# Narrow-head attention: a new order of the pipeline's steps, a deeper lead, and the mask and the value bias moved

### What does this kernel compute?

```python
q = x @ Wq.T + bq; k = context @ Wk.T + bk; v = context @ Wv.T + bv      # layer 2
scores = einsum('bhtd,bhcd->bhtc', q, k) / sqrt(d)
out = einsum('bhtc,bhcd->bhtd', softmax(scores), v)                      # then @ Wo + bo
...
K_all = einsum('nd,edk->enk', kf, Wk_b); Kf = K_all[buckets, rows]       # layer 3: 8 buckets, V alike
attend = (query_times[:, :, None] - key_times[:, None, :] < 0) | padding
scores = where(attend, scores, NEG_INF)
```

### What does the change do?

Each engine's step lists its work in a new order, and the lead grows from two tiles to five: the input is loaded and normalised five tiles ahead, turned four ahead, projected three ahead, scored two ahead. The scores of tile n+2 stand in front of the turning of tile n+1's probabilities. The value product has a PSUM bank apart from the projections, and there are four value buffers in place of two. In layer 3 the mask (now bf16) is multiplied by an identity into the scores' PSUM; the value bias of layer 2 goes through the output weights into the output bias once, and ScalarE copies the values out in both layers. The loop body has four steps and runs twice; before, it had two and ran seven times.

```diff
     def steps(eng, own, step):
-        def static(n):
-            step(n, n % 2, [0 <= n + k < NT for k in range(3)] + [0 <= n - 1 < NT])
+
+        def one(n, u, inside):
+            step(n, u, {k: inside or 0 <= n + k < NT for k in range(-BEHIND, AHEAD + 1)})
             if own:
                 own.restart()
-        for n in range(-2, 2):
-            static(n)
-        with eng.Fori(1, NT // 2 - 1) as i:
-            for u in range(2):
-                step(2 * i + u, u, [True] * 4)
-                if own:
-                    own.restart()
-        for n in range(NT - 2, NT + 1):
-            static(n)
+        first, last = 2, NT - AHEAD - 1
+        rounds = (last - first + 1) // 4
+        for n in range(-AHEAD, first):
+            one(n, n % 4, False)
+        with eng.Fori(0, rounds) as i:
+            for k in range(4):
+                one(4 * i + first + k, (first + k) % 4, True)
+        for n in range(first + 4 * rounds, NT + BEHIND):
+            one(n, n % 4, False)
 
...
     def pe(p):
+        def values(t, u):
+            p.wait_ge(ev["pT"].sem, ev["pT"].base + t + 1)
+            p.wait_ge(ev["kept2"].sem, ev["kept2"].base + t + 1)
+            if some(t):
+                p.wait_ge(ev["o_scaled"].sem, ev["o_scaled"].base + t)
+            for c in range(8):
+                for b in range(2):
+                    ins = p.matmul(heads[64 * b:64 * b + 64, c, 0:18], m.PT8[:, c, 64 * b:64 * b + 64],
+                                   v_block(u, b, c), start=True, stop=True, tile_position=(0, 64 * b))
+            ins.then_inc(ev["pv"].sem, 1)
+
+        def output(t):
+            p.wait_ge(ev["oT"].sem, ev["oT"].base + t + 1)
+            p.matmul(m.OPS[:, 0:128], m.ident[:, :], a.bias, start=True, stop=False)
+            p.matmul(m.OPS[:, 0:128], m.OT1[:, :], a.w_out, start=False, stop=True).then_inc(ev["out"].sem, 1)
+
+        def projections(t, u):
+            p.wait_ge(ev["xT"].sem, ev["xT"].base + t + 1)
+            if some(t):
+                p.wait_ge(ev["kept1"].sem, ev["kept1"].base + t)
+            for w in a.pieces[1].get("needs", []):
+                p.wait_ge(ev[w].sem, ev[w].base + t + 1)
+            a.pieces[0]["pe"](p, q_bank, t, u).then_inc(ev["piece0"].sem, 1)
+            a.pieces[1]["pe"](p, k_bank, t, u).then_inc(ev["piece1"].sem, 1)
+            if some(t):
+                p.wait_ge(ev["kept2"].sem, ev["kept2"].base + t)
+            a.pieces[2]["pe"](p, v_bank, t, u).then_inc(ev["piece2"].sem, 1)
+
+        def scores(t):
+            if some(t):
+                p.wait_ge(ev["shifted"].sem, ev["shifted"].base + t)
+            p.wait_ge(ev["kept0"].sem, ev["kept0"].base + t + 1)
+            p.wait_ge(ev["heads_split"].sem, ev["heads_split"].base + t + 1)
+            m.hold(p)
+            if a.mask:
+                for h in range(2):
+                    p.matmul(m.PS[:, h * 512:h * 512 + 512].rearrange("q (c k) -> q c k", c=8), m.ident16[:, :], a.mask(t),
+                             start=True, stop=False)
+            for h in range(2):
+                for b in range(2):
+                    r = slice(64 * h, 64 * h + 64)
+                    ins = p.matmul(m.PS[64 * b:64 * b + 64, h * 512:h * 512 + 512], m.QB[r, 64 * b:64 * b + 64],
+                                   m.KT8[r, :, 64 * b:64 * b + 64], start=a.mask is None, stop=True)
+            ins.then_inc(ev["scores"].sem, 1)
+
+        def turn_input(t, u):
+            p.wait_ge(ev["xn"].sem, ev["xn"].base + t + 1)
+            p.wait_ge(m.cx_loaded[u], a.cx_base + 8 * t - 8 * u + 16)
+            if some(t):
+                p.wait_ge(ev["kept2"].sem, ev["kept2"].base + t)
+            p.transpose(m.TPS[:, 0:128], m.xn[:, u, :], m.ident[:, :])
+            p.transpose(m.TPS[:, 128:256], m.cx[:, u, :], m.ident[:, :]).then_inc(ev["x_turned"].sem, 1)
+
+        def turn_output(t):
+            p.wait_ge(ev["o_scaled"].sem, ev["o_scaled"].base + t + 1)
+            if some(t):
+                p.wait_ge(ev["done"].sem, ev["done"].base + t)
+            p.transpose(o_bank, m.O[:, :], m.ident[:, :]).then_inc(ev["o_turned"].sem, 1)
+
+        def turn_probs(t, u):
+            p.wait_ge(ev["exped"].sem, ev["exped"].base + t + 1)
+            if some(t):
+                p.wait_ge(ev["pT"].sem, ev["pT"].base + t)
+            for c in range(8):
+                ins = p.transpose(m.PTP[:, c * P:(c + 1) * P],
+                                  m.PROB2[:, u * 1024 + c * P:u * 1024 + (c + 1) * P], m.ident[:, :])
+            ins.then_inc(ev["p_turned"].sem, 1)
+
         def step(n, u, on):
             if on[0]:
+                values(n, u)
+            if on[-1]:
+                output(n - 1)
+            if on[3] and not a.dve_front:
+                projections(n + 3, (u + 3) % 2)
             if on[2]:
+                scores(n + 2)
+            if on[0]:
+                turn_output(n)
             if on[1]:
+                turn_probs(n + 1, (u + 1) % 2)
+            if on[3] and a.dve_front:
+                projections(n + 3, (u + 3) % 2)
+            if on[4]:
+                turn_input(n + 4, u % 2)
         steps(p, None, step)
 
...
     def act(s):
+        def keep_qkv(t):
+            s.wait_ge(ev["piece1"].sem, ev["piece1"].base + t + 1)
+            if some(t):
+                s.wait_ge(ev["scores"].sem, ev["scores"].base + t)
+            a.pieces[0]["act"](s, q_bank).then_inc(ev["kept0"].sem, 1)
+            if some(t):
+                s.wait_ge(ev["heads_split"].sem, ev["heads_split"].base + t)
+            a.pieces[1]["act"](s, k_bank).then_inc(ev["kept1"].sem, 1)
+
         def step(n, u, on):
             if on[1]:
                 s.wait_ge(ev["shifted"].sem, ev["shifted"].base + n + 2)
+                w = (u + 1) % 2
+                pr = m.PROB2[:, w * 1024:w * 1024 + 1024]
                 s.activation(pr, pr, ACT.Exp, scale=a.scale).then_inc(ev["exped"].sem, 1)
+            if on[3] and not a.dve_front:
+                keep_qkv(n + 3)
             if on[0]:
                 s.wait_ge(ev["o_turned"].sem, ev["o_turned"].base + n + 1)
                 s.activation(m.OT1[:, :], o_bank, ACT.Copy).then_inc(ev["oT"].sem, 1)
+            if on[1]:
+                s.wait_ge(ev["p_turned"].sem, ev["p_turned"].base + n + 2)
+                if on[0]:
+                    s.wait_ge(ev["pv"].sem, ev["pv"].base + n + 1)
+                s.activation(m.PT8[:, :, :], m.PTP[:, :].rearrange("p (c q) -> p c q", c=8), ACT.Copy)\
+                    .then_inc(ev["pT"].sem, 1)
+            if on[3]:
+                if a.dve_front:
+                    keep_qkv(n + 3)
+                s.wait_ge(ev["piece2"].sem, ev["piece2"].base + n + 4)
+                if some(n):
+                    s.wait_ge(ev["pv"].sem, ev["pv"].base + n)
+                keep_v(s, (u + 3) % 4).then_inc(ev["kept2"].sem, 1)
+            if on[4]:
+                s.wait_ge(ev["x_turned"].sem, ev["x_turned"].base + n + 5)
+                s.activation(m.cT[:, :], m.TPS[:, 128:256], ACT.Copy)
+                s.activation(m.xT[:, :], m.TPS[:, 0:128], ACT.Copy).then_inc(ev["xT"].sem, 1)
         steps(s, None, step)
 
...
         def step(n, u, on):
             if on[1]:
+                t, pr = n + 1, prob((u + 1) % 2)
                 v.wait_ge(ev["scores"].sem, ev["scores"].base + t + 1)
                 if some(t - 1):
                     v.wait_ge(ev["p_turned"].sem, ev["p_turned"].base + t - 1)
+                v.tensor_reduce(mx, PSv, AX.X, ALU.max).then_inc(own.sem, own.one())
                 v.wait_ge(own.sem, own.n)
+                v.tensor_tensor(pr, PSv, wide(mx), ALU.subtract).then_inc(ev["shifted"].sem, 1)
             if on[0]:
                 v.wait_ge(ev["pv"].sem, ev["pv"].base + n + 1)
                 v.reciprocal(rs, heads[:, :, 16:18]).then_inc(own.sem, own.one())
...
                 v.tensor_tensor(m.O[:, :].rearrange("q (h c x) -> q c h x", h=2, c=8),
                                 heads[:, :, 0:16].rearrange("q c (h x) -> q c h x", h=2),
                                 rs.unsqueeze(3).to_broadcast([128, 8, 2, 8]), ALU.mult).then_inc(ev["o_scaled"].sem, 1)
+            if on[3] and a.dve_front:
+                a.dve_front(v, own, n + 3, (u + 3) % 2)
+            if on[-1]:
+                v.wait_ge(ev["out"].sem, ev["out"].base + n)
+                a.finish(v, own, n - 1).then_inc(ev["done"].sem, 1)
+                if some(n - 1):
+                    v.bn_stats(m.st[:, bass.ds(n - 2, 1), :].rearrange("p a s -> p (a s)"),
+                               a.out[:, bass.ds((n - 2) * D, D)]).then_inc(own.sem, own.one())
+            if on[5]:
+                t = n + 5
+                if some(t - 1):
+                    v.wait_ge(ev["x_turned"].sem, ev["x_turned"].base + t - 1)
+                a.normalise(v, own, t, (u + 5) % 2)
...
+        s_bias2 = sem("value_bias_through_output")
+
+        def bias2_pe(p):
+
```

(132 more changed lines are left out.)

### What does the profiler show before the change?

One profiled execution on the slowest core, in us unless ns is written; L12 is line 12 of the kernel. 1 busy time (PEld: TensorE's weight loads), 2 busy tenths in 40 slices (PEclk: granted clock), 3 DMA queues, 4 the chain that ended last, 5 costly groups with the idle time before them and its releaser, 6 DMA issues.

```text
span 2755.9 us, 43698 instructions
## 1 busy us (share of the span) xinstructions
PE 2129.2 (77%) x16832; PEld 1660.8 (60%) x16992; DVE 1481.7 (54%) x3443; ACT 921.2 (33%) x1663; POOL 357.1 (13%) x243
## 2 busy tenths in 40 slices
PE   4996777676765999969986999676888888857843
PEld 3885666465554666657775676454666666646632
DVE  5664888676664444435553221564445454547665
ACT  2442333311111333225552333343444343423322
POOL 1111111121112000201112000220010110102110
PEclk9998898788886999989996999897989898969965
DMA  8000000100000000010004000000000000000000
GB/s 185 1 0 1 1 0 0 62 1 0 0 0 9 1 0 0 1 35 5 6 2 86 0 0 1 10 6 0 1 0 0 0 0 0 1 3 7 6 0 16
DMA packets 53373, 30.87 MB, mean 11 GB/s; under 512 B 19031, under 2 KB 49575, under 8 KB 53031
## 3 DMA queue, kind: packets, MB, share of 16 engines
q1 hardware_dynamic: 53287, 29.69, 4.4%
HBM read 28.63 MB, written 1.05 MB: 11 GB/s over the span
## 4 chain that ended last, share of the span: by engine, by line
PE 55%; DVE 27%; ACT 9%; issue 5%; POOL 1%; DVEq 1%; SPq 1%; DMA 0%; ACTq 0%; POOLq 0%
PE PTP L1426 8%; PE RING L1410 7%; PE RING L863 5%; PE PS L1964 4%; PE RING L1964 3%; PE PTP L1964 3%; PE PS L1414 2%; PE TPS L1964 2%; PE OPS L243 2%; PE PS L184 2%; PE OPS L1964 1%; PE PS L191 1%; PE PTP L164 1%; PE RING L219 1%; DVE work_arena L341 1%
## 5 line engine op out<-in xcount | busy, mean ns | idle before, releaser
L1426 PEld LDWEIGHTS PTP<-arena_a,work_arena 112*128 112x128 f32 (+1 forms) x2048 | 237.1, 192 | 14.8 <-issue 12.0
L1426 PE MATMUL PTP<-arena_a,work_arena 112*128 112x128 f32 (+1 forms) x2048 | 237.8, 275 | 0.0
L863 PE MATMUL RING<-xT,arena_b 128*128 128x128 f32 x1024 | 156.4, 316 | 79.2 <-ACT xT L274 78.0
L380 POOL TENSOR_TENSOR work_arena<-work_arena,rs 128x1024 f32<-128x1024 f32 (+1 forms) x64 | 108.0, 1687 | 796.1 <-DVE rs L357 600.1
L863 PEld LDWEIGHTS RING<-xT,arena_b 128*128 128x128 f32 x1024 | 143.2, 224 | 92.9 <-issue 62.4
L1486 DVE SCALAR_TENSOR_TENSOR work_arena<-PTP,RW,work_arena 128x128 f32<-128x128 f32 x224 | 63.1, 344 | 213.6 <-PE PTP L1426 213.6
L1463 ACT ACTIVATE work_arena<-RING,QS 112x512 f32<-112x512 f32 x128 | 87.9, 687 | 224.3 <-PE PS L1414 224.3
L1500 DVE SCALAR_TENSOR_TENSOR work_arena<-PS,QS,work_arena 112x512 f32<-112x512 f32 x128 | 95.8, 750 | 98.5 <-ACT work_arena L1463 98.2
L1410 PE MATMUL RING<-work_arena,arena_a 128*112 128x512 bf16 x384 | 108.6, 393 | 29.5 <-DVE work_arena L1500 18.0
L1466 ACT ACTIVATE work_arena<-RING 128x512 f32<-128x512 f32 x128 | 76.4, 597 | 147.1 <-PE RING L1410 147.1
L311 ACT ACTIVATE work_arena<-work_arena 128x1024 f32<-128x1024 f32 (+1 forms) x64 | 60.8, 950 | 189.2 <-DVE work_arena L341 132.7
(11 more groups left out here) (437 smaller groups left out, 4645.4 us busy)
## 6 DMA issues: line engine op xcount, KB each, us to landing
arena_a<-in_L_ffn_w SPq DMA_DIRECT2D x2, 1792.0 KB, 18.7
cx<-in_ctx SPq DMA_DIRECT2D x48, 64.0 KB, 1.8
arena_b<-in_L_ffn_experts_inter SPq DMA_DIRECT2D x1, 2048.0 KB, 12.2
arena_a<-in_L_ffn_experts_out SPq DMA_DIRECT2D x8, 256.0 KB, 4.7
arena_a<-in_L_ffn_w SPq DMA_DIRECT2D x8, 224.0 KB, 7.7
arena_b<-in_L_xattn_W_fused SPq DMA_DIRECT2D x1, 1088.0 KB, 5.1
arena_b<-in_L_xattn_Wkv SPq DMA_DIRECT2D x1, 1024.0 KB, 5.9
arena_a<-in_itok_BxS SPq DMA_DIRECT2D x2, 512.0 KB, 5.8
```

Of the source, the lines that this page charges most:

```text
L380: g.tensor_tensor(Pv, Pv, bk(rs), ALU.mult).then_inc(ev["probs"].sem, 1)
L863: ins = p.matmul(bank[:, c * P:(c + 1) * P], w[:, col0 + (4 * j + c) * P:col0 + (4 * j + c + 1) * P], m.xT[:, :], start=True, stop=True)
L1426: ins = p.matmul(m.PTP[:, (e % 2) * 512 + i * P:(e % 2) * 512 + (i + 1) * P], m.UTE[0:kf, e % 2, c, i * P:(i + 1) * P], w_out(e, c), start ...
```

### How fast was the old version?

| What | Value |
|---|---|
| median of three runs | 2757.2 us (2756.33 to 2758.6) |
| profiled execution, its span | 2758.01 us, 2755.9 us |
| TensorE, VectorE, ScalarE, GpSimd busy | 2129.2, 1481.7, 921.2, 357.1 us |
| exponentials of layer 2, first and last start | 1740.48 and 1856.45 us |
| first and last exponential of both layers (32 in all) | 1740.5 and 2640.8 us |
| clearing of the value buffer (128x1032 f32), VectorE, one per layer | 918 ns |
| one bf16 multiplication of 128x512 elsewhere in the kernel, mean | 393 ns |

### What happened to the run time?

Run time went up by 0.79%.

The kernel became slower: 2778.67 us median of five runs (2771.29 to 2781.26) against 2756.33 us before (median of five runs), a ratio of 1.0079 with a 95% interval of 1.0062 to 1.0096. That is a loss of 0.8%, small but clear of the noise. The profiled execution took 2779.94 us, with a span of 2778.2 us.

What follows compares the result with a forecast made beforehand. TensorE was taken to bound the layer-3 loop, with most gaps closing in both layers. Gains of 14 us (layer 3) and 5 us (layer 2), less some 3 us, left 16 us: 2741 us, range 2726 to 2752.

Steps and rivals of the forecast that it cites:

- The wait: Layer 2: input turning of tile n+4 waits for ScalarE's probabilities' copy (1.02 us) and four value copies (0.91 us), about 2.1 us.
- a layer-2 tile at 7.4 us: Layer 2: a tile falls from 7.75 us to 7.4 us with fewer tails, a gain of 0.3 us.
- the 5.9 us of products a tile: Layer 2, kernel before: TensorE's work in a 7.75 us tile, beside 1.9 us of gaps.
- the 0.6 us taken off for shorter tails of products: Layer 2: the forecast said only "with fewer tails I put 7.4 us", giving the tails no size of their own.
- the sentence on the slower side: Layer-2 wait plus lower clock makes 8.2 us a tile, layer 3 only holds pace: about 2766 us; chance of slower 0.06.
- The sum had 5 us to gain in layer 2: Layer 2: a gain of 0.3 us a tile over sixteen tiles, entered as 5 us of the 19 us.
- A gain of 0.9 us a tile: Layer 3: about 8.4 us work, 0.5 mask, 1.1 wait, less some 0.3 of tails: 9.7 us a tile against 10.59.
- the 14 us of the sum: Layer 3: a gain of 0.9 us a tile over sixteen tiles, entered as 14 us of the 19 us.
- 0.5 in the sum and 0.8 as its limit: Layer 3: two bf16 mask multiplications on TensorE, 0.39 us each by the table, at most 0.8 us, counted as 0.5.
- the allowance for the larger clearing and the deeper lead: Pipeline start: larger clearing of the value buffer and deeper fill give back some 3 us of the 19 us gained.

### Why was the prediction wrong?

**The main cause: TensorE's half clock in layer 2, set off by one idle stretch in every tile.** The new order puts the turning of a later tile's input right behind the turning of the probabilities, and that input turning waits until ScalarE has copied the probabilities (1.02 us) and the values (0.89 us). TensorE idles 2.07 us there, in one piece. Behind it the granted clock falls to the lower level, 1.2 GHz, for most of the tile: the mean of layer 2 went from 0.95 to 0.66, the value product from 1.11 to 1.82 us and the scores from 1.09 to 1.99 us, and a tile from 7.75 to 10.17 us. From its first to its last exponential layer 2 took 23.8 us more (139.81 against 115.97), while layer 3 gained only 11.4 us. Filling the idle stretch with 14 useless transposes, with the wait for the same copies left in place, brought the clock to 1.00, the tile to 7.10 us and the kernel from 2778.67 to 2744.8 us. Copying the values ahead of the probabilities, which splits the wait into two of about 0.7 us, gave 6.35 us in undisturbed tiles and 2739.67 us for the kernel. So the loss is the clock, and not the time of the wait itself, the longer program or the copies' move to ScalarE.

Whether the length of the one stretch or all the idle time of a tile brings the clock down was not tested by itself. Before the change TensorE's waits added up to about 1.8 us a tile in layer 2 and 2.1 us in layer 3, but in pieces of at most 0.8 and 1.3 us, and the clock was 0.95 and 1.00; that speaks for the length. It isn't shown, though: with the values copied first, pieces of 0.7 us still gave 0.94.

The Trainium skill, "TensorE: Matmul & The Clock Gate", section "HAM oscillation — how this bites in real kernels", tells of a matmul kernel whose every loop iteration has a wait for data from memory that throttles TensorE, so that each iteration starts cold again. The trace agrees on the pattern, with a wait for ScalarE's copies in its place: 2.07 us idle and then the half rate, in every tile. It differs on the length: the waits in the section's example are given as about 3 to 5 us, and here 2.07 us were enough.

**The wait was foreseen, its price wasn't.** The prediction named this wait, sized it at 2.1 us (2.07 measured) and put a layer-2 tile at 7.4 us. The step that failed is the work in that sum: it took over the 5.9 us of products a tile from the trace before, as if they kept their rate behind the longer wait. Measured were 8.0 us (64.10 us of busy time over the eight tiles from 1769.67 to 1851.05). With the idle stretch filled the same products ran from 1800.45 to 1805.30, in 4.85 us, and the tile took 7.10 us. So the size of the wait was right and the clock was missing. The 7.4 us were in part luck: 5.9 of work and 2.1 of waiting make 8.0, and the 0.6 us taken off for shorter tails of products were not worked out. A lower clock appeared only in the sentence on the slower side, as 8.2 us a tile with layer 3 at its old pace; the fall was larger. The sum had 5 us to gain in layer 2; its exponentials spread over 23.8 us more.

The trace before held a sign of it. Its layer-2 tiles took 7.4 to 7.5 us with every fourth about 8.5 us, and there the turning of the probabilities took 1.96 us in place of 1.09: the half rate, at a clock of 0.95 on average. One such product and a later one at the usual rate, in the kernel before:

```profile
1773.59 1.96 PE L460 MATMUL PTP<-table_ident,work_arena 128*128 128x128 f32 x8 [0.67 <-ACT work_arena L549]
...
1789.61 1.09 PE L460 MATMUL PTP<-table_ident,work_arena 128*128 128x128 f32 x8 [0.57 <-ACT work_arena L549]
```

With gaps of 0.4 to 0.8 us the clock already came down now and then, so one gap of 2.1 us was a risk to be priced in the likeliest case.

**Layer 3: the right direction, half the size in a tile.** A gain of 0.9 us a tile was expected, to 9.7 us; the steady tile went from 10.59 to about 10.2 us. One wait was missed: the turning of the output needs the tile before it to be finished, and VectorE had that behind a selection of 1.7 us. TensorE waited 0.28 to 0.38 us for it in each tile. With VectorE finishing that tile ahead of the selection, undisturbed tiles took 9.8 us, near the 9.7 expected, but the half rate in every fourth or fifth tile took the gain back. From its first to its last exponential the layer gained 11.4 us, not far from the 14 us of the sum, and that is in part luck: some 7.6 us of it come from the two first and the two last spacings and not from the steady tiles. The mask on TensorE cost little: its two products show 0.61 us together, against 0.5 in the sum and 0.8 as its limit.

**The start of the pipeline cost more than 3 us.** That was the allowance for the larger clearing and the deeper lead. Up to the first exponential layer 2 lost 2.2 us and layer 3 lost 4.3 us; of this the larger clearing is 0.85 us a layer (1.77 against 0.92 us). The rest fits the work of later tiles that each engine's list now puts ahead of the first one, which no run tested: in layer 3 ScalarE now also copies the second tile's values and the third tile's input before the first exponential.

### What carries over to other kernels?

When work is reordered, sum not only the waits of TensorE but look at the longest single one in a loop: several short gaps that become one long one can cost twice, once as idle time and once as half the clock behind it (here one of 2.07 us, and 3.1 us a tile). Where the profile before already shows the clock below 1.00 in the loop, or one product at twice its usual length every few iterations, product durations can't be carried over to another order. Of two copies that stand in front of a wait, the one whose source is ready early belongs first in the list of the engine that makes them; here that order alone was worth 39.0 us (2778.67 to 2739.67).

### What did the runs show that was not expected?

Useless work made the kernel faster: 14 transposes a tile (1.69 us) in an idle stretch saved 3.1 us a tile. The opposite also showed: taking a wait of 0.3 to 0.4 us out of layer 3, whose clock had been 1.00, was followed by the half rate in every fourth or fifth tile (9.8 and 11.5 us in place of an even 10.2), and nothing was won. Shorter gaps therefore don't promise the full clock; with the values copied first no wait in layer 2's steady tiles was above about 0.7 us, and the mean clock was still 0.94.
